# The last stage of an eight-core attention and mixture kernel, run by halves of the queries

## The edit

The end runs by halves of the queries. The router's steps are done for each half by itself, the first half's last six steps by POOL, which now follow from two tanh values (of the margin by 0.5 and by -0.5) in place of `lead` and `either`. The gated rows are made directly as parts: ACT writes `f_hi` from `x1T` with the gate as scale, DVE writes `f_lo` from `x1T`, the gate and `f_hi`, and `fT` is gone. The last unit is turned into two banks, the low half into the first bank of the other group, so that DVE copies the high part and ACT the low part. The loop order within the projection is by part. On PE the hidden sums of the first half are put around the last projection, 7 warm-keeping products stand ahead of the last turn, and the others (12, 4 and 11 before) are cut into 3, 3, 3, 3 and 6. The second half's `mixed` is made in two pieces.

```diff
@@ -1539,12 +1539,12 @@
     att = [sb(f"att{i}", by_query) for i in range(2)]
     att_hi, att_lo = ([sb(f"{name}{i}", by_query, F16) for i in range(2)] for name in ("att_hi", "att_lo"))
     att_parts = sb("att_parts", [P, 2, IC, ROWS], F16)
-    x1T, fT = sb("x1T", [P, KT, ROWS]), sb("fT", [P, KT, ROWS])
+    x1T = sb("x1T", [P, KT, ROWS])
     f_hi, f_lo = sb("f_hi", [P, KT, ROWS], F16), sb("f_lo", [P, KT, ROWS], F16)
     logits, top = sb("logits", [P, QB, EXPERTS]), sb("top", [P, QB, 8])
     top_no, top_no32 = sb("top_no", [P, QB, 8], U32), sb("top_no32", [P, QB, 2])
-    margin, tanh = sb("margin", [P, QB]), sb("tanh", [P, QB])
-    first, second, either, lead, weight = (sb(name, [P, QB, EXPERTS]) for name in ("first", "second", "either", "lead", "weight"))
+    margin, tanh, pair = sb("margin", [P, QB]), sb("tanh", [P, QB, 2]), sb("pair", [P, QB, 2])
+    first, second, weight = (sb(name, [P, QB, EXPERTS]) for name in ("first", "second", "weight"))
 
     LOW_ROW = 32
     weight_split16 = sb("weight_split16", [P, QB, 64], F16)
...
@@ -1659,6 +1659,11 @@
     VERDICT_UNIT, MEASURE_AT = 4, 13
     verdict_at = of_unit(VERDICT_UNIT)[0:1, P - 1:P]
 
+    last_low = o_bank[1][0][:, 0:KT * P].rearrange("p (c b i) -> p c b i", c=KT, b=HALF_NB)
+
+    MIXED_PARTS = ((0, slice(0, MT)), (1, slice(0, MT // 2)), (1, slice(MT // 2, MT)))
+    MARGIN_AT, NUMBERS_AT = (3, 8), (5, 10)
+
     OUTPUTS_FROM = len(tiles) - 7
 
 
...
@@ -1743,6 +1748,19 @@
         for _ in late:
             pass
 
+        pool.wait_ge(tanh_set, 1)
+        G.tensor_scalar(pair[:, 0, :], tanh[:, 0, :], 1.0, FFN_SCALE / 2, ALU.add, ALU.mult).then_inc(early_router, 1)
+        pool.wait_ge(router, NUMBERS_AT[0])
+        pool.wait_ge(early_router, 1)
+        G.tensor_scalar(first[:, 0, :], kept.expert_no[:, :], top_no32[:, 0, 0:1], pair[:, 0, 0:1], ALU.is_equal, ALU.mult).then_inc(early_router, 1)
+        G.tensor_scalar(second[:, 0, :], kept.expert_no[:, :], top_no32[:, 0, 1:2], pair[:, 0, 1:2], ALU.is_equal, ALU.mult).then_inc(early_router, 1)
+        pool.wait_ge(early_router, 3)
+        G.tensor_tensor(weight_split16[:, 0, 0:EXPERTS], first[:, 0, :], second[:, 0, :], ALU.add).then_inc(early_router, 1)
+        G.tensor_tensor(weight[:, 0, :], first[:, 0, :], second[:, 0, :], ALU.add).then_inc(early_router, 1)
+        pool.wait_ge(early_router, 5)
+        G.tensor_tensor(weight_split16[:, 0, LOW_ROW:LOW_ROW + EXPERTS], weight[:, 0, :], weight_split16[:, 0, 0:EXPERTS], ALU.subtract
+                        ).then_inc(early_router, 1)
+
     def run_act(act, redo=False):
         A = nc.scalar.activation
         A(table_out[:, :], ident[:, 0:1], ACT.Exp)
@@ -1795,27 +1813,39 @@
             for op, i in beside[t]:
                 if op == "row":
                     row(i)
-        att_high(UNITS - 1)
-        A(table_out[:, :], ident[:, 0:1], ACT.Gelu)
-
+        def gated_high(q):
+
+            at = slice(P * q, P * (q + 1))
+            act.wait_ge(x1_set, q + 1)
+            for m in range(KT):
+                A(f_hi[:, m, at], x1T[:, m, at], ACT.Copy, scale=kept.gate[:, m:m + 1]).then_inc(f_hi_set, 1)
 
         def hidden_of(q):
             act.wait_ge(h_sums, q + 1)
             A(hidden[:, q, :, :], by_tile(h_bank[q], MT), ACT.Gelu, scale=1 / WSCALE).then_inc(h_set, 1)
 
+        def tanh_of(q):
+            act.wait_ge(router, MARGIN_AT[q])
+            A(tanh[:, q, 0:1], margin[:, q:q + 1], ACT.Tanh, scale=0.5)
+            A(tanh[:, q, 1:2], margin[:, q:q + 1], ACT.Tanh, scale=-0.5).then_inc(tanh_set, 1)
+
+        att_high(UNITS - 1)
+        gated_high(0)
+        act.wait_ge(turned_back, UNITS)
+        A(att_parts[:, 1, IC - KT:IC, in_queries(UNITS - 1)], last_low.rearrange("p c b i -> p c (b i)"), ACT.Copy).then_inc(last_low_set, 1)
+        A(table_out[:, :], ident[:, 0:1], ACT.Gelu)
+        gated_high(1)
+        tanh_of(0)
+        hidden_of(0)
+        tanh_of(1)
+        hidden_of(1)
         for q in range(QB):
             at = slice(P * q, P * (q + 1))
-            act.wait_ge(f_set, KT * (q + 1))
-            A(f_hi[:, :, at], fT[:, :, at], ACT.Copy).then_inc(f_hi_set, 1)
-        hidden_of(0)
-        act.wait_ge(router, 3)
-        A(tanh[:, :], margin[:, :], ACT.Tanh, scale=0.5).then_inc(tanh_set, 1)
-        hidden_of(1)
-        act.wait_ge(weight_turned, 1)
-        A(weightT[0:LOW_ROW + EXPERTS, :], turn_bank[0:LOW_ROW + EXPERTS, 0:ROWS], ACT.Copy).then_inc(weightT_set, 1)
-        for q in range(QB):
-            act.wait_ge(mixed_set, q + 1)
-            A(mixed_hi[:, q, :, :], mixed[:, q, :, :], ACT.Copy).then_inc(mixed_hi_set, 1)
+            act.wait_ge(weight_turned, q + 1)
+            A(weightT[0:LOW_ROW + EXPERTS, at], turn_bank[0:LOW_ROW + EXPERTS, at], ACT.Copy).then_inc(weightT_set, 1)
+        for i, (q, at) in enumerate(MIXED_PARTS):
+            act.wait_ge(mixed_set, i + 1)
+            A(mixed_hi[:, q, at, :], mixed[:, q, at, :], ACT.Copy).then_inc(mixed_hi_set, 1)
         if redo:
             store(act)
 
@@ -1911,71 +1941,70 @@
             dve.wait_ge(att_hi_set, u + 1)
             V.tensor_tensor(att_lo[u % 2][:, :, :], att[u % 2][:, :, :], att_hi[u % 2][:, :, :], ALU.subtract).then_inc(att_lo_set, 1)
 
+        def last_parts():
+            dve.wait_ge(turned_back, UNITS)
+            V.tensor_copy(att_parts[:, 0, IC - KT:IC, in_queries(UNITS - 1)], of_unit(UNITS - 1)[:, 0:KT * P].rearrange("p (c q) -> p c q", c=KT)).then_inc(att_split, 1)
+
         def residual(q):
 
             at = slice(P * q, P * (q + 1))
             dve.wait_ge(y_sums, q + 1)
             V.scalar_tensor_tensor(out=x1T[:, :, at], in0=by_tile(y_bank[q], KT), scalar=1 / WSCALE, in1=kept.x_rows[:, :, at],
                                    op0=ALU.mult, op1=ALU.add).then_inc(x1_set, 1)
+
+        def gated_low(q):
+            at = slice(P * q, P * (q + 1))
             dve.wait_ge(x1_set, q + 1)
             for m in range(KT):
-                V.tensor_scalar(fT[:, m, at], x1T[:, m, at], kept.gate[:, m:m + 1], None, ALU.mult).then_inc(f_set, 1)
-
-        def gated_low(q):
-            at = slice(P * q, P * (q + 1))
-            dve.wait_ge(f_hi_set, q + 1)
-            V.tensor_tensor(f_lo[:, :, at], fT[:, :, at], f_hi[:, :, at], ALU.subtract).then_inc(f_split, 1)
-
+                dve.wait_ge(f_hi_set, KT * q + m + 1)
+                V.scalar_tensor_tensor(out=f_lo[:, m, at], in0=x1T[:, m, at], scalar=kept.gate[:, m:m + 1], in1=f_hi[:, m, at],
+                                       op0=ALU.mult, op1=ALU.subtract).then_inc(f_split, 1)
+
+        def margin_of(q):
+
+            dve.wait_ge(logit_sums, q + 1)
+            V.scalar_tensor_tensor(out=logits[:, q, :], in0=l_bank[:, EXPERTS * q:EXPERTS * (q + 1)], scalar=1 / WSCALE, in1=kept.bg_wide[:, :],
+                                   op0=ALU.mult, op1=ALU.add).then_inc(router, 1)
+            dve.wait_ge(router, MARGIN_AT[q] - 2)
+            V.max(top[:, q, :], logits[:, q, :]).then_inc(router, 1)
+            dve.wait_ge(router, MARGIN_AT[q] - 1)
+            V.tensor_tensor(margin[:, q:q + 1], top[:, q, 0:1], top[:, q, 1:2], ALU.subtract).then_inc(router, 1)
+
+        def numbers_of(q):
+            V.max_index(top_no[:, q, :], top[:, q, :], logits[:, q, :]).then_inc(router, 1)
+            dve.wait_ge(router, NUMBERS_AT[q] - 1)
+            V.tensor_copy(top_no32[:, q, :], top_no[:, q, 0:2]).then_inc(router, 1)
 
         normalize(UNITS - 1)
         residual(0)
         dve.wait_ge(att_lo_set, UNITS - 1)
         att_low(UNITS - 1)
-        parts(UNITS - 1)
         gated_low(0)
+        last_parts()
+        margin_of(0)
         residual(1)
+        numbers_of(0)
         gated_low(1)
-
-        dve.wait_ge(logit_sums, 1)
-        V.scalar_tensor_tensor(out=logits[:, :, :], in0=l_bank[:, 0:QB * EXPERTS].rearrange("p (q e) -> p q e", q=QB), scalar=1 / WSCALE,
-                               in1=kept.bg_wide[:, :].rearrange("p (a e) -> p a e", a=1).broadcast_to((P, QB, EXPERTS)),
-                               op0=ALU.mult, op1=ALU.add).then_inc(router, 1)
-        dve.wait_ge(router, 1)
-        for q in range(QB):
-            last = V.max(top[:, q, :], logits[:, q, :])
-        last.then_inc(router, 1)
-        dve.wait_ge(router, 2)
-        V.tensor_tensor(margin[:, :], top[:, :, 0], top[:, :, 1], ALU.subtract).then_inc(router, 1)
-        for q in range(QB):
-            last = V.max_index(top_no[:, q, :], top[:, q, :], logits[:, q, :])
-        last.then_inc(router, 1)
-        dve.wait_ge(router, 4)
-        V.tensor_copy(top_no32[:, :, :], top_no[:, :, 0:2]).then_inc(router, 1)
-        dve.wait_ge(router, 5)
-        for q in range(QB):
-            for n, to in enumerate((first, second)):
-                last = V.tensor_scalar(to[:, q, :], kept.expert_no[:, :], top_no32[:, q, n:n + 1], FFN_SCALE / 2, ALU.is_equal, ALU.mult)
-        last.then_inc(router, 1)
-        dve.wait_ge(router, 6)
```

(148 more changed lines are left out.)

## The program it belongs to

```python
def reference(x, cond, ...):                      # x: (2, 1024, 256)
    x = x + attention(gru(x, cond, W, W_b, U, U_b), Wq, Wk, Wv, Wo, phase, slopes)
    return x + ffn(haar_gate(x, cond, W1, b1, W2, b2), Wg, bg, W1, W2)

def attention(...):   # 16 heads of 64, 4 key/value heads, causal, ALiBi slopes
    ...
    return out @ Wo.T

def haar_gate(v, q_pool, W1, b1, W2, b2):
    gate = sigmoid(silu(q_pool @ W1.T + b1) @ W2.T + b2)[:, None, :]
    ...               # all Haar levels, each times the gate, put together again
    return v + a

def ffn(x, Wg, bg, W1, W2):                       # 8 experts of rank 64, 2 of them used
    logits = xf @ Wg.T + bg
    top_gates, top_idx = top_k(logits, 2)
    top_gates = softmax(top_gates)
    h = gelu(einsum('nd,erd->enr', xf, W1))
    eout = 2.0 * einsum('enr,edr->ned', h, W2)
    return sum(top_gates * eout[top_idx])
```

## Where the time went without the edit

| | us |
|---|---|
| median of 3 runs | 262.22 |
| lowest, highest | 258.37, 268.26 |
| the profiled execution: its time | 262.4 |
| its span, slowest core (core 2) | 260.2 |
| spans of the 8 cores | 258.8, 256.6, 260.2, 256.0, 260.2, 255.4, 258.7, 259.0 |
| mean granted TensorE clock of the 8 cores | 0.968, 0.992, 0.961, 0.993, 0.960, 0.990, 0.973, 0.973 |
| busy on core 2: PE, DVE, ACT, POOL | 222.8, 181.8, 164.2, 105.3 |

### Its profile

How to read it: one execution, slowest core, us unless ns; L and a number is a source line. 1 busy time by engine, 2 the same in 40 slices (tenths; PEclk the granted TensorE clock), 3 DMA queues, 4 the chain that set the end, 5 groups by cost and what they waited for, 6 DMA issues and landing times.

```text
span 260.2 us, 7264 instructions; the slowest of 8 cores (255.4 to 260.2 us)
## 1 busy us (share of the span) xinstructions
PE 222.8 (86%) x2875; PEld 161.4 (62%) x2875; DVE 181.8 (70%) x517; ACT 164.2 (63%) x388; POOL 105.3 (40%) x187
## 2 busy tenths in 40 slices
PE   0098999999989999989899988878988998999693
PEld 0046666766657887777777775545555665678683
DVE  4668876776557999977777775883886576681572
ACT  3567676777675678444449826546994888894440
POOL 2243000002450000875545551042787979898000
PEclk9999999999999999999999999975995899999799
DMA  6799600000000000000000000001020010000001
GB/s 91 268 224 307 148 3 0 3 0 3 1 4 0 3 1 0 3 4 3 3 3 0 3 4 3 20 0 24 19 46 0 3 23 0 3 4 4 4 0 47
DMA packets 8316, 8.28 MB, mean 32 GB/s; under 512 B 2454, under 2 KB 6614, under 8 KB 8278
## 3 DMA queue, kind: packets, MB, share of 16 engines
q1 hardware_dynamic: 7440, 6.99, 10.8%
q10 hardware_dynamic: 838, 0.79, 1.0%
HBM read 6.73 MB, written 0.26 MB: 27 GB/s over the span
## 4 chain that ended last, share of the span: by engine, by line
PE 31%; ACT 13%; DVE 13%; issue 4%; DVEq 0%; ACTq 0%
PE gru_bank L1254 7%; PE gru_bank L1444 3%; PE att_bank L2085 3%; ACT off L774 3%; ACT k_a L665 3%; PE att_bank L2029 3%; PE att_bank L2060 3%; DVE peak L1855 2%; PE att_bank L2107 2%; PE att_bank L2061 2%; ACT probs L1789 2%; ACT probs_hi L1790 2%; ACT q_a L1763 1%; ACT k_a L1761 1%; PE att_bank L2200 1%
## 5 line engine op out<-in xcount | busy, mean ns | idle before, releaser
L1737 POOL TENSOR_TENSOR probs_lo<-probs,probs_hi 128x512 f16<-128x512 f32 (+3 forms) x48 | 44.0, 933 | 13.4 <-ACT probs_hi L1790 12.0
L1855 DVE TENSOR_REDUCE peak<-att_bank 128x1 f32<-128x512 f32 (+3 forms) x48 | 25.6, 554 | 16.5 <-PE att_bank L2032 12.9
L1789 ACT ACTIVATE probs<-att_bank 128x512 f32<-128x512 f32 (+3 forms) x48 | 23.8, 495 | 11.5 <-PE att_bank L2063 8.1
L774 ACT ACTIVATE off<-gru_bank 128x128 f16<-128x128 f32 x32 | 8.9, 278 | 24.1 <-PE gru_bank L1444 21.1
L1790 ACT ACTIVATE probs_hi<-att_bank 128x512 f16<-128x512 f32 (+3 forms) x48 | 23.7, 494 | 0.0
L2029 PE MATMUL att_bank<-k_a,q_a 67*128 67x512 f16 (+3 forms) x48 | 16.6, 360 | 3.7 <-DVE peak L1855 2.9
L2060 PE MATMUL att_bank<-q_a,k_a 97*128 97x512 f16 (+3 forms) x48 | 17.0, 353 | 2.2 <-ACT probs_hi L1790 1.1
L1206 PE MATMUL gru_bank<-xT_hi,w_hi 128*128 128x512 f16 x24 | 7.3, 452 | 12.5 <-ACT w_hi L631 12.5
L1073 DVE SCALAR_TENSOR_TENSOR off_rh<-gru_bank,by_r 128x128 f16<-128x128 f32 x32 | 9.3, 291 | 11.8 <-PE gru_bank L1254 11.8
L2061 PE MATMUL att_bank<-q_b,k_b 128*128 128x512 f16 (+3 forms) x48 | 16.9, 352 | 0.0
L1278 PE MATMUL gru_bank<-fine_t,w_hi 128*128 128x128 f16 x168 | 13.0, 220 | 2.9 <-DVE fine_t L980 1.5
(11 more groups left out here) (350 smaller groups left out, 757.8 us busy)
## 6 DMA issues: line engine op xcount, KB each, us to landing
xT<-in_xT SPq DMA_DIRECT2D x2, 512.0 KB, 7.5
wo_raw<-in_woT SPq DMA_DIRECT2D x2, 512.0 KB, 9.3
w_raw<-in_W ACTq DMA_DIRECT2D x1, 512.0 KB, 9.4
w_raw<-in_W SPq DMA_DIRECT2D x1, 512.0 KB, 4.0
wq_raw<-in_wqT SPq DMA_DIRECT2D x1, 512.0 KB, 7.4
w_raw<-in_w1T SPq DMA_DIRECT2D x1, 512.0 KB, 8.0
w_raw<-in_w2T SPq DMA_DIRECT2D x1, 512.0 KB, 10.5
k_b<-k_a SPq DMA_DIRECT2D x3, 128.0 KB, 2.4
```

The lines of the kernel that those rows point to most:

```text
L774: A(off[:, :, :], off_at(l), ACT.Copy).then_inc(off_set, 1)
L1737: G.tensor_tensor(tile_view(probs_lo[r], t), tile_view(probs[r], t), tile_view(probs_hi[r], t), ALU.subtract).then_inc(probs_split, 1)
L1789: A(tile_view(probs[r], t), tile, ACT.Exp, scale=SCORE_SCALE)
L1855: V.tensor_reduce(peak[:, c, g, qb:qb + 1], m_bank[turns.index(("max", i)) % 2][:, 0:max_width(i)], AX.X, ALU.max).then_inc(peak_done, 1)
```

## Timing with the edit

Change in run time: -1.2%.

| | before | changed |
|---|---|---|
| median, us | 261.85 (20 runs) | 258.17 (20 runs) |
| lowest, highest, us | 258.37, 268.26 | 256.14, 267.47 |
| spans of the 8 cores in the profiled execution, us | 255.4 to 260.2 | 255.4, 252.9, 255.0, 252.9, 254.1, 254.1, 253.9, 254.1 |
| mean granted clock of the 8 cores | 0.960 to 0.993 | 0.988 to 1.000 |

The ratio of the changed kernel to the one before is 0.9883, with a 95% interval of 0.9856 to 0.9909: 1.2% or 3.1 us faster. The medians, over all 20 executions, lie 3.7 us apart; the ratio leaves out executions in a slower state that every kernel on all 8 cores sometimes shows, in which the cores of one die run at a lower granted clock.

What follows compares the result with a forecast made beforehand. The prediction took the last 20 us, a chain without slack on core 2, the slowest, as what the change acts on. Its terms, 1.5 + 1.4 + 0.2 = 3.1 us of gain, led to 259.1 us, range 255.8 to 261.8.

Steps and rivals of the forecast that it cites:

- the clock, 1.5 us: End of core 2: at kept clock, first-half hidden sums give 1.15 us and projection and logits some 0.35, together 1.5 us.
- the seven products keep the clock: Seven products ahead of the last turn, with half the hidden sums ahead of the projection, fill PE's idle time before the fall.
- the router by halves, 1.4 us: Second term: first half's weights made under the second half's hidden sums; spread starts 1.4 us nearer, beyond the clock's gain.
- the shorter way to the last turn, 0.2 us: Third term: DVE's shorter way to the last turn near the kernel's end gives 0.2 us.
- POOL's six steps at 0.61 us each take back 1.3 us: First half's weights: six dependent POOL steps take 3.7 us, PE waits for them in order, about 1.3 us taken back.
- The strongest way to a slower end: Clock falls later, under second-half hidden sums; POOL's steps exceed 5 us, both halves' spread follows them: about 263.5 us.
- Cores with full clock gain only the second term: Cores that held the clock gain only the router by halves, 1.4 us, but they end 4 us earlier.

## Looking back

### Why the prediction was right in its time and wrong in two of its terms

It forecast 259.1 us from 262.2, a gain of 3.1; measured were 258.17 us and a ratio of 0.9883 (0.9856 to 0.9909), again 3.1 us. Two of the three terms were mis-sized, one by 0.7 us too much and one by 0.3 too little. In the end of the kernel the three measure 2.80 us together at most, against 3.1; that the forecast and the measured time agree to a tenth is luck.

**The main cause** is the end of the kernel taken by halves of the queries, above all the router's small steps. Measured on each core from the last reciprocal to the last output step, that stretch went from 14.95 us at full TensorE clock, or up to 15.75 where the clock had fallen, to 12.90 us on all eight cores. Of the 2.05 us at full clock the router by halves makes 1.48: with the router's steps alone put back for both halves together, the stretch was 14.38 us. The gated rows made as parts make 0.52: with the float32 copy put back it was 13.42 us. The rest, 0.05 us, holds everything else (PE's order, the last unit in two banks, `mixed` in two pieces) and was not tried apart. The clock adds up to 0.80 us to this stretch on cores where it had fallen; that this part reached the kernel's time is not shown (see the first step).

- *Step: the clock, 1.5 us. Failed in size.* The prediction took the halved duration of the first half's hidden sums (2.58 to 1.43 us) and of the projection as gain. With full clock and nothing else changed (seven warm-keeping products put into the kernel before) the stretch was 14.95 us against 15.75 at most: 0.80 us. The time of that kernel was no lower: 262.01 us against 262.36, ratio 1.0051 (1.0014 to 1.0088), and on its cores with a mean clock of 0.972 or more the mean span was 256.4 us against 256.7. The hidden sums did run at full rate, but behind them PE waited 0.5 us for the second half's `f_lo` from DVE, a wait that the slow products had hidden. The trace of before had this in core 3, which kept full clock in this stretch; its chain of waits (start us, us, what):

```profile
242.51 0.44 DVE f_lo L1927
242.95 0.05 issue
243.00 0.32 PE att_bank L2119 x6
...
243.34 0.19 DVE logits L1940
...
246.14 0.19 DVE weight_split L1970
...
249.07 2.84 PE att_bank L2200 x48
```

  There are no hidden sums (L2126) on it at all; the logits (L2119) follow on `f_lo`. On core 2, whose clock had fallen, the 2.58 us of hidden sums stood on the chain only because they were slow.
- *Step: the seven products keep the clock. Not needed here.* Without them the changed kernel had clock 1.00 and 12.90 us on all eight cores, in the one execution taken. Before, PE was busy for 1.07 of the 3.00 us behind the last reciprocal, and six of eight cores then fell; with either idle time of PE filled, by the seven products alone or by the rest of the change alone, 1.95 or 1.94 of 3.00 us, none did.
- *Step: the router by halves, 1.4 us. Right.* Measured 1.48. The forecast put all of it at the start of the spread and left the stretch from there to the last products as it was; on core 3 the first spread came 1.61 us nearer to the second half's logits, and that stretch grew from 1.94 to 2.09 us. On core 3 of the changed kernel (chain of waits; the spread of each half is L2174):

```profile
240.49 0.63 DVE f_lo L1960 x2
...
241.17 0.20 PE att_bank L2154 x2
241.37 1.36 PE att_bank L2164 x24
242.73 0.45 PE att_bank L2191 x3
...
243.59 0.39 PE att_bank L2174 x4
...
244.51 0.39 PE att_bank L2174 x4
244.91 0.77 PE att_bank L2191 x6
245.68 2.80 PE att_bank L2250 x48
```

```profile
241.41 0.17 DVE L1966 SCALAR_TENSOR_TENSOR logits<-att_bank,bg_wide 128x8 f32<-128x8 f32 x1 [0.30 <-PE att_bank L2154]
```

  The second half's hidden sums now stand where the router's 2.80 us on DVE stood: the router's work is hidden under them. Before, too, DVE worked beside these sums, but PE then waited for the weights of both halves, which were ready 2.99 us behind the second half's logits. Now it starts with the first half's, and POOL had them ready at 242.91, 1.50 us behind the same logits (241.41, the row of DVE's timeline above). From there to the last products it takes as long as before, 2.77 and 2.74 us. A half's steps end sooner because there are fewer of them, not because they are smaller: a DVE subtraction of 128x16 took 0.17 us, one of 128x8 also 0.17. The Trainium skill, VectorE: DVE Perf Modes, section "The TRN2 errata — SBUF-src ops pay a fixed extra latency per instruction", gives (N+151)/0.96 ns for a float32 `tensor_tensor`; by it, as an estimate, 174 and 166 ns. The traces agree; the two subtractions write float16, and the float32 steps beside them took the same, `lead` of 128x16 0.17 and `weight` of 128x8 0.16.
- *Step: the shorter way to the last turn, 0.2 us. Too small.* Up to the second half's residual it was right: on core 3 that came 4.12 us behind the last reciprocal before and 3.92 in the changed kernel. What the forecast left out lies behind the residual, where `f_hi` no longer waits for `fT`: from the residual to the second half's logits 2.25 us became 1.89. With `fT` put back alone, `att_lo` came 0.34 us later and the whole stretch was 0.52 us longer.
- *Doubt: POOL's six steps at 0.61 us each take back 1.3 us. Did not come.* On core 3 they ran from 240.94 to 242.91, 1.97 us with their hand-offs:

```profile
240.94 0.21 POOL L1752 TENSOR_SCALAR pair<-tanh 128x2 f32<-128x2 f32 x1 [5.70 <-ACT tanh L1830]
241.34 0.41 POOL L1755 TENSOR_SCALAR first<-expert_no,top_no,pair 128x8 f32<-128x8 f32 x1 [0.18 <-POOL pair L1752]
...
242.67 0.24 POOL L1761 TENSOR_TENSOR weight_split<-weight,weight_split 128x8 f16<-128x8 f32 x1
```

  PE came to the turn of these weights at 243.01, after the hidden sums and beside three warm-keeping products, so POOL was done 0.1 us ahead of it. The 0.61 us came from a tile 16 times as wide. With the six steps on DVE the stretch was 13.58 us, 0.68 longer.
- *The strongest way to a slower end,* a fall of the clock under the second half's hidden sums and POOL beyond 5 us, did not happen: clock 1.00 on all cores, POOL 1.97 us.
- *Cores with full clock gain only the second term. Right in kind, too small:* cores 1 and 3 gained 2.05 us, the router's 1.48 and the gated rows' 0.52 as well; cores 4 and 6 gained 2.85.

What the end stretch does not explain is the spread of the times. In every profile the cores with a mean clock below 0.972 had fallen between 170 and 210 us, ahead of the first output projection (226.9 us on core 3 of the kernel before) and so of everything that the change touches, and the slowest core is often one of them: in the changed kernel such cores had a span of 257.1 us on average and the others 253.8. Among those others the mean was 256.7 us in the kernel before and 256.0 with the router put back, but these two were measured at another time than the changed kernel. Beside them the changed kernel without the seven products, whose end stretch is the same 12.90 us, had 254.5 in its one execution. So spans of different times differ by some 0.7 us for the same end, and how much of the 3.1 us is the clock's part cannot be read from them.

### What to carry to other kernels

A duration that a low clock doubles is gained back only down to the next wait: look at a core of the same execution that kept its clock, and take the difference of the two chains, not that of the slow instructions. Where small dependent steps stand between two matrix stages, give the stage's input in two parts and put the matrix work of the second part under the steps of the first; the small steps cost by count, so that each part's chain must also have fewer of them. A second engine that is slower on each step is still worth it when its result is ready before the matrix engine comes to it.

### What the runs showed of the hardware

- The clock fell behind a stretch of 3.00 us with PE busy for 1.07, but only on six of eight cores that ran the same program with the same idle times; two kept 1.00. With 1.94 or 1.95 us busy none of eight fell, in one execution each of two kernels.
- POOL's additions and subtraction of 128x8 took 0.20 to 0.24 us and DVE's 0.16 to 0.17, but `is_equal` and multiply with two per-partition operands took 0.40 to 0.41 on POOL and 0.28 to 0.29 on DVE. The Trainium skill, GPSIMD Engine Reference, section "3.1 Elementwise — side-by-side cycle accounting", gives a ratio of 1.96 for a `tensor_tensor` of 2048 elements; at 8 elements the traces show 1.2 to 1.4.
- Two activations of 128x128 with a per-partition scale took 0.69 us together on ACT, and the first was ready for DVE after 0.41; one of 128x256 took 0.40 to 0.43. In halves the cast costs more, and its reader on DVE started 0.51 us behind the cast's start, against 0.45 for the whole.
